# Grouped attention in one block: operands selected on TensorE, maxima's rows written by GpSimd, the late mixes copied by VectorE

## The edit

The two blocks become one. The stacking DMAs and the way of the queries through DRAM are gone. TensorE selects the operand rows by a product with a 0/1 matrix that GpSimd builds (`pick`), and ScalarE copies the results to `q_op` and `k_op`, with 64 rows for each group and two groups in one tile. The order of the groups is `ORDER`. The maxima are split before they are turned; ScalarE copies the turned rows, and GpSimd multiplies them by a head mask into `q_op` (of the first group ScalarE writes them itself). From the sixth group on (`BY_VECTOR = 5`) VectorE and not ScalarE copies the mix. LEAD goes from 14 to 9. Only the core of the diff is shown; the waits that follow from it are left out.

```diff
-COPIES = 4
-OPERAND = 96
...
+ROWS, MAX_ROW = 64, 32
+PRODUCTS = ((0, 0, 0), (1, 0, 1), (3, 1, 0))
 EARLY = 2
-STACKED_EARLY = 2
+KEY_PICKS = ((0, 0), (0, 1), (1, 0), (1, 1), (0, 2), (1, 2), (0, 3), (1, 3))
+ORDER = (0, 2, 1, 3, 4, 6, 5, 7)
+def op_rows(g):
+    return slice(ROWS * (g % 2), ROWS * (g % 2) + ROWS)
...
+    pick = sb("pick", [P, 2, 4, 2, P], F32R)
+    ones_col = sb("ones_col", [P, 1])
+    own_head = sb("own_head", [P, PER])
+    bank_a, bank_b = [*core.banks], [scope.enter_context(nc.psum_tensor(f"g_b{i}", [P, HALF], F32)) for i in range(4)]
+    out_ps, q_ps, v_ps = bank_b[0:2], bank_b[2], bank_b[3]
+    pick_ps = [v_ps, q_ps, v_ps, q_ps, v_ps, q_ps] + [bank_a[3], q_ps] * 3
+    S_ps, mix_ps = bank_a[0:3], bank_a[3]
+    E_ps, turn_ps = bank_b[0:3], bank_b[3]
...
+    BY_VECTOR = 5
+    LEAD, PICK_AT = 9, (0, 1, 3, 5, 6)
+    SLOTS = 3 * QUAD
+    MIX_LAG, TURN_LAG, MAX_LAG = 2, 6, 5
+    EXPS = GROUPS * UNITS
+    first_scores = [(n, j, 0) for n in range(EARLY) for j in range(PER)]
+    FIRST = len(first_scores)
+    scores = first_scores + [(n, j, h) for n in range(GROUPS) for j in range(PER) for h in range(2) if n >= EARLY or h]
+    ended = [max(m for m, (g, _, _) in enumerate(scores) if g == n) + 1 for n in range(GROUPS)]
...
+    max_rows = lambda g: slice(ROWS * (g % 2) + MAX_ROW, ROWS * (g % 2) + MAX_ROW + 2 * PER)
+    max_step = lambda n: ended[n] + (MAX_LAG if n else 3)
+    max_exp = lambda n: max_step(n) - FIRST - LEAD
+    mix_step = lambda n: FIRST + LEAD + UNITS * (n + 1) + MIX_LAG + TURN_LAG
...
-            sp.wait_ge(q_lo_ready, dk)
-            spill_queries(sp, b)
-            stack_queries(sp, b)
-            sp.wait_ge(lo_ready, 1)
-            for g in range(EARLY):
-                stack_keys(sp, b, g, tokens(0), b["k_first"][g])
-            sp.wait_ge(lo_ready, 2)
-            for g in range(STACKED_EARLY):
-                stack_keys(sp, b, g, tokens(1), b["k_stacked"][g])
...
-            link(pool.memset(b["q_op"][64:OPERAND].bitcast(F32), 0.0))
-            pool.memset(b["k_op"][64:OPERAND].bitcast(F32), 1.0).then_inc(op_ready, 1)
-            pool.wait_ge(op_ready, 1)
-            link(pool.memset(b["v"][:, :, :, DH:], 0.0))
-            link(pool.memset(b["v"][:, :, :, DH:DH + 1], 1.0))
...
+            link(pool.memset(ones_col[:, :], 0.0))
+            for half in range(2):
+                a = ROWS * half + MAX_ROW
+                link(pool.memset(ones_col[a:a + DH, :], 1.0))
+            link(pool.memset(pick[:, :, :, :, :].bitcast(F32), 0.0))
+            v = pick[:, :, :, :, :].rearrange("p w j r (h c e) -> p w j r h c e", h=2, e=DH)
+            for n, (r, qp, kp) in enumerate(PRODUCTS):
+                pool.tensor_copy(v[:, 0, :, qp, :, r, :],
+                                 core.ident[:, :].rearrange("p (h j e) -> p j h e", h=2, e=DH)).then_inc(pick_ready, 1)
+                pool.wait_ge(pick_ready, 2 * n + 1)
+                pool.tensor_copy(v[:, 1, :, kp, :, r, :],
+                                 core.ident[:, :].rearrange("p (j h e) -> p j h e", h=2, e=DH)).then_inc(pick_ready, 1)
+                pool.wait_ge(pick_ready, 2 * n + 2)
+            link(pool.memset(values[:, :, :, DH:], 0.0))
+            link(pool.memset(values[:, :, :, DH:DH + 1], 1.0))
+            for half in range(2):
+                a = ROWS * half + MAX_ROW
+                link(pool.tensor_tensor(own_head[a:a + 2 * PER, :], core.ident[a:a + 2 * PER, a:a + PER],
+                                        core.ident[a:a + 2 * PER, a + PER:a + 2 * PER], ALU.add))
+            pool.sem_inc(sel_ready, 1)
+            pool.wait_ge(ob_loaded, 16)
+            pool.tensor_tensor(core.x[:, OWN, :], core.x[:, OWN, :], ob_row[:, :], ALU.add).then_inc(x_biased, 1)
+            pool.wait_ge(x_biased, 1)
+            for n in range(1, GROUPS):
+                g = ORDER[n]
+                rows_at = max_rows(g)
+                pool.wait_ge(max_copied, n)
+                pool.wait_ge(max_row_ready, n)
+                pool.tensor_tensor(q_op[rows_at, :, g // 2, :],
+                                   turned_max[rows_at, n % 2, :].unsqueeze(1).broadcast_to([2 * PER, PER, P]),
+                                   bcast(own_head[rows_at, :], P), ALU.mult).then_inc(max_row_ready, 1)
...
+            def pick_queries(j):
+                if j == 0:
+                    pe.wait_ge(pick_ready, 6)
+                    pe.wait_ge(q_lo_ready, dk)
+                if j >= 2:
+                    pe.wait_ge(op_ready, j - 1)
+                bank = pick_ps[j]
+                for part, q in enumerate((qT_hi, qT_lo)):
+                    last = pe.matmul(bank[:, :], pick[:, 0, j, part, :], q[:, :, :].rearrange("p m t -> p (m t)"),
+                                     start=(part == 0), stop=(part == 1))
+                last.then_inc(picked, 1)
...
+            def pick_keys(i):
+                h, p = KEY_PICKS[i]
+                pe.wait_ge(lo_ready, h + 1)
+                pe.wait_ge(op_ready, 4 + i - 1)
+                for part, k in enumerate((kT_hi, kT_lo)):
+                    last = pe.matmul(pick_ps[4 + i][:, :], pick[:, 1, p, part, :], k[:, tokens(h)],
+                                     start=(part == 0), stop=(part == 1))
+                last.then_inc(picked, 1)
...
+                          k_op[op_rows(g), g // 2, tokens(h)], start=True, stop=True).then_inc(scored, 1)
...
+                pe.matmul(turn_ps[max_rows(ORDER[n]), 0:P], max_parts[:, n % 2, :, :].bitcast(F32).rearrange("p r j -> p (r j)"),
+                          core.ident[:, :], start=True, stop=True, skip_group_check=True).then_inc(max_turned, 1)
...
+                          k_op[op_rows(g), g // 2, u * P:(u + 1) * P], q_op[op_rows(g), :, g // 2, :],
+                          start=True, stop=True).then_inc(keyed, 1)
...
+            keep_running(pe, core, q_ps, 3)
+            project_queries()
+            project(0)
+            pick_queries(0)
+            pick_queries(1)
+            ln.tensor_turn(pe, 4)
+            ln.tensor_turn(pe, 5)
+            project(1)
+            ln.tensor_turn(pe, 6)
+            ln.tensor_turn(pe, 7)
+            pick_queries(2)
+            pick_queries(3)
+            pick_keys(0)
+            pick_keys(1)
+            project(2, ((0,), (1,), (2,), ()))
+            pe.wait_ge(op_ready, 5)
+            turn_values(0)
+            score(3)
+            project(3, ((4,), (5,), (), ()), lambda: pick_keys(2))
+            score(6)
+            score(7)
             for t in range(EXPS + LEAD):
-                if t < len(scores):
-                    score(t)
+                m = t + FIRST
+                if m < len(scores):
+                    score(m)
+                if t < LEAD:
+                    keep_running(pe, core, E_ps[0], 0 if t in PICK_AT else 1)
+                if t in PICK_AT:
+                    pick_keys(3 + PICK_AT.index(t))
+                if t == 1:
...
+            def picked_out(n):
+                act.wait_ge(picked, n + 1)
+                bank = pick_ps[n]
+                if n < 4:
+                    act.copy(q_op[:, n, :, :].rearrange("p g t -> p (g t)"), bank[:, :]).then_inc(op_ready, 1)
+                else:
+                    if n == 4:
+                        act.wait_ge(pick_ready, 6)
+                    h, p = KEY_PICKS[n - 4]
+                    act.activation(k_op[:, p, tokens(h)], bank[:, :], ACT.Identity,
+                                   bias=ones_col[:, 0:1]).then_inc(op_ready, 1)
+            def max_row_out(n):
+                act.wait_ge(max_turned, n + 1)
+                g = ORDER[n]
+                if n:
+                    if n >= 3:
+                        act.wait_ge(max_row_ready, n - 1)
+                    act.copy(turned_max[max_rows(g), n % 2, :], turn_ps[max_rows(g), 0:P]).then_inc(max_copied, 1)
+                    return
+                act.wait_ge(sel_ready, 1)
+                for j in range(PER):
+                    last = act.activation(q_op[max_rows(g), j, g // 2, :], turn_ps[max_rows(g), 0:P], ACT.Copy,
+                                          scale=own_head[max_rows(g), j:j + 1])
+                last.then_inc(max_row_ready, 1)
...
+            unit(0)
+            picked_out(0)
+            picked_out(1)
+            ln.scalar_hi(act, 4)
+            ln.scalar_hi(act, 5)
+            unit(1)
+            ln.scalar_hi(act, 6)
+            ln.scalar_hi(act, 7)
+            for n in range(2, 6):
+                picked_out(n)
+            unit(2)
+            picked_out(6)
+            unit(3)
+            for n in range(7, 12):
+                picked_out(n)
+            for n in range(GROUPS):
+                if max_exp(n) < 0:
+                    max_row_out(n)
             for e in range(EXPS):
+                for n in range(GROUPS):
+                    if e == max_exp(n):
+                        max_row_out(n)
...
-            def maxima_hi(n):
-                dve.wait_ge(max_turned, n + 1)
```

(165 more changed lines are left out.)

295 lines of the change are left out of this document (75 added, 220 removed).

## The program it belongs to

```python
def softermax(x, axis=-1):
    m = jnp.max(x, axis=axis, keepdims=True)
    p = jnp.exp2(x - m)
    return p / jnp.sum(p, axis=axis, keepdims=True)
q = (x @ q_w.T + q_b).reshape(B, S, NUM_HEADS, HEAD_DIM).transpose(0, 2, 1, 3)
k = (x @ k_w.T + k_b).reshape(B, S, NUM_KV_HEADS, HEAD_DIM).transpose(0, 2, 1, 3)
v = (x @ v_w.T + v_b).reshape(B, S, NUM_KV_HEADS, HEAD_DIM).transpose(0, 2, 1, 3)
k = jnp.repeat(k, GROUP_SIZE, axis=1)
v = jnp.repeat(v, GROUP_SIZE, axis=1)
scale = 1.0 / math.sqrt(HEAD_DIM)
attn = jnp.einsum('bhqd,bhkd->bhqk', q, k * scale)
attn = softermax(attn, axis=-1)
out = jnp.einsum('bhqk,bhkd->bhqd', attn, v)
```

## Baseline

| what | value |
|---|---|
| median of the runs | 444.12 us |
| profiled execution | 445.47 us; span of its slowest core 443.7 us |
| spans of the eight cores | 438.6 to 443.7 us, mean granted clock 0.966 to 0.980 |
| busy: TensorE, VectorE, ScalarE, GpSimd | 90%, 59%, 42%, 27% of the span |
| the two grouped-attention blocks | about 312.8 to 413.9 us of the span |

### Its profile

One profiled execution on the slowest core, in us unless ns is written; L12 is line 12 of the kernel. 1 busy time (PEld: TensorE's weight loads), 2 busy tenths in 40 slices (PEclk: granted clock), 3 DMA queues, 4 the chain that ended last, 5 costly groups with the idle time before them and its releaser, 6 DMA issues. The chain is left out here.

```text
span 443.7 us, 6276 instructions; the slowest of 8 cores (438.6 to 443.7 us)
## 1 busy us (share of the span) xinstructions
PE 399.6 (90%) x2188; PEld 289.7 (65%) x2188; DVE 259.9 (59%) x738; ACT 184.1 (42%) x501; POOL 121.0 (27%) x110
## 2 busy tenths in 40 slices
PE   0799999989999988787899999999977899999896
PEld 0588777856777766566688788877865555543552
DVE  3856411986667757759751534555782898971240
ACT  0712011058777776734621222332220236778220
POOL 0744601814333332209643000000750021120000
PEclk9999999989999999998999999999996959999999
DMA  7950000930000000005000000000393252000000
GB/s 205 311 175 0 0 1 0 269 124 0 2 2 1 2 1 1 1 1 143 0 0 1 1 1 1 0 1 0 119 106 37 54 98 42 2 1 2 1 1 24
DMA packets 14304, 19.24 MB, mean 43 GB/s; under 512 B 2288, under 2 KB 9008, under 8 KB 14272
## 3 DMA queue, kind: packets, MB, share of 16 engines
q1 hardware_dynamic: 13440, 18.24, 16.6%
q10 hardware_dynamic: 320, 0.56, 0.4%
q0 software_dynamic: 512, 0.03, 0.1%
HBM read 15.91 MB, written 0.79 MB: 38 GB/s over the span
## 5 line engine op out<-in xcount | busy, mean ns | idle before, releaser
L615 ACT ACTIVATE a_prob<-a_prob,a_neg_max 128x128 f32<-128x128 f32 x128 | 49.8, 391 | 35.9 <-DVE a_neg_max L680 35.9
L504 POOL TENSOR_TENSOR a_prob<-a_prob,a_row_inv 128x512 f32<-128x512 f32 x32 | 33.3, 1040 | 65.9 <-DVE a_row_inv L687 65.9
L1526 ACT ACTIVATE g_prob<-g_E 128x512 f32<-128x512 f32 x64 | 35.1, 605 | 21.0 <-PE g_E L1473 20.8
L1175 DVE TENSOR_REDUCE b_neg_part<-g_S 128x1 f32<-128x512 f32 x56 | 36.5, 681 | 5.3 <-PE g_S L1171 5.0
L979 ACT COPY f_h_sb<-f_up 128x512 f32<-128x512 f32 x16 | 9.4, 588 | 53.7 <-PE f_up L28 53.7
L680 DVE CUSTOM_DVE_ANT_0 a_prob<-bank,a_mask 128x128 f32<-128x128 f32 x128 | 29.2, 285 | 4.2 <-PE bank L532 4.2
L26 PE MATMUL c_conv<-c_ln_xT_hi,conv_lo 128*128 128x512 f32 x72 | 30.0, 417 | 0.9 <-DVE c_ln_xT_lo L210 0.9
L27 PE MATMUL c_conv<-c_ln_xT_lo,conv_hi 128*128 128x512 f32 x72 | 29.3, 407 | 0.0
L28 PE MATMUL c_conv<-c_ln_xT_hi,conv_hi 128*128 128x512 f32 x72 | 29.3, 407 | 0.0
L1171 PE MATMUL g_S<-b_k_op,b_q_op 96*128 96x512 f32 x56 | 26.6, 498 | 1.1 <-DVE b_neg_part L1175 0.5
L1473 PE MATMUL g_E<-b_q_op,b_k_op 96*128 96x512 f32 x64 | 26.6, 444 | 0.8 <-ACT g_prob L1526 0.4
(11 more groups left out here) (290 smaller groups left out, 980.5 us busy)
## 6 DMA issues: line engine op xcount, KB each, us to landing
raw<-in_conv_w SPq DMA_DIRECT2D x3, 768.0 KB, 13.3
raw<-in_AT SPq DMA_DIRECT2D x1, 2048.0 KB, 12.6
raw<-in_Bm SPq DMA_DIRECT2D x1, 2048.0 KB, 17.5
x<-in_x SPq DMA_DIRECT2D x6, 256.0 KB, 13.1
gqa_raw<-in_qwT SPq DMA_DIRECT2D x1, 1024.0 KB, 7.3
b_ow<-in_owT SPq DMA_DIRECT2D x1, 1024.0 KB, 5.9
b_q_op<-q_dram SPq DMA_DIRECT2D x4, 256.0 KB, 9.4
b_k_op<-b_kT_hi SPq DMA_DIRECT2D x12, 64.0 KB, 2.3
```

Source lines behind the costliest of these rows:

```text
L504: pool.tensor_tensor(p, p, bcast(row_inv[:, n, :], P), ALU.mult).then_inc(prob_ready, 1)
L615: last = act.activation(p, p, ACT.Exp, bias=neg_max[:, n, j:j + 1], scale=-1.0, accum_out=row_sum[:, n, j:j + 1])
L1175: return dve.tensor_reduce(b["neg_part"][:, g, j, h:h + 1], bank[:, :], AX_X, ALU.max, negate=True)
L1526: act.activation(prob[:, e % SLOTS, :], E_ps[e % RING][:, :], ACT.Exp, scale=SCALE).then_inc(exp_ready, 1)
```

## Expected

Operand hand-over, then the pace of scores and maxima, was taken to bound the kernel where the change acts. Gains of 11 + 0.7 + 3.3 + 1 = 16 us, less 2 for waits, gave 444.1 - 14 = 430 us, range 423 to 437.

## On the chip

New time over old: 0.9718, so faster.

The changed kernel takes 432.03 us (median of 4 runs, 431.21 to 432.59), before 444.5 us on the same chip: ratio 0.9718, 95% interval 0.9692 to 0.9743, or 12.5 us less. The forecast was 430 us (423 to 437).

A forecast was written before the change was run, and what follows sets the result against it.

The forecast's parts named there:

- The ninth maximum: After the operand hand-over, with no block boundary: should start at about 340 us, 11 us earlier than 351.03.
- The 56 maxima behind it: From the ninth maximum to the last merge: 44 us kept, against 44.7 before; small merge added, two copies per group lost.
- Five fewer exponentials after the last maximum: Tail after the last maximum: exponentials lag 9 steps, not 14, saving 3.3 us at 5.36 us for eight.
- ScalarE sets the last pace: Final exponentials: ScalarE sets their pace, so giving its 0.58 us mix copies to VectorE saves about 1 us.
- 2 us off for waits in the chain of selections: Operand selections on TensorE: 2 us deducted from the 16 us gain for waits in this new chain.
- The clock: Half projection before the second block's first maximum: ran at granted clock 0.58; with scores inside, to take about 4 us.
- The strongest rival: Selections 4 us later, GpSimd's row products stalling eight groups 2 us each: 450 us; slower by over 0.5%: chance 0.04.

## Looking back

### Why the prediction came out right, and which steps of it missed

The time was forecast at 430 us and measured at 432.03; before it was 444.5. The largest cause that was shown alone is that the operands no longer come by DMA. Before, the queries were spilled to DRAM and stacked back and the keys stacked by transfers, and TensorE waited for them with the first score. With all these transfers and their waits left out of the old kernel, on constant operands, the ninth maximum of the scores (the first of the old second block) came 5.7 us earlier and the end of the attention 5.3 us; with GpSimd's long fill moved as well it was 7.1 and 6.3. The fill moved alone gave 0.6 us at the end, though VectorE's two normalisations fell from 8.0 to 2.9 us: TensorE then waited 4.8 us for DMA and not 3.1. Of the 5.7 us about 3.0 are the wait itself and 2.7 go with the lower clock: on two cores of the old kernel that were at the full clock from 335 to 345 us the ninth maximum came at 34.0 and 34.2 us, against a median of 37.2, and without the transfers it came at 31.0 us on the cores at the full clock. The second cause was not in the forecast: pairs of products on different halves of TensorE's rows, worth 5.3 us against the same kernel without them.

That the total came so close is in part luck: the forecast took 14 us off, the stretches below gave 9.3 + 1.8 + 2.7 = 13.8 us, and inside them terms that it lacked cancelled.

- **The ninth maximum, forecast 11 us earlier.** Measured 9.3 us as the median over the cores. Right in kind, 1.7 us too large, and 1.0 of it comes from the core it was read from: the slowest core's ninth maximum came 38.2 us after the start of the attention where the median was 37.2, and on the two profiled slowest cores the gain is 10.3 us. Of the 9.3, the old kernel without transfers and with a moved fill shows 7.1; the other 2.1 belong to the new order of the work and the missing block boundary together and were not separated.
- **The 56 maxima behind it, forecast 44 us and not 44.7.** From the ninth maximum to the last merge (where VectorE joins the last group's maxima) it was 45.1 us before and 43.3 after. The number nearly holds; the reason does not. The forecast priced the shorter lag only where it gives back, after the last maximum. But with the exponentials 9 steps behind the scores and not 14, five more of the scoring steps carry an exponent product too. At the full clock the stretch from the first exponential to the last merge takes 33.4 us in the old kernel (with filler products that keep the clock up), 38.8 in the changed kernel with the groups in their natural order, which takes nearly all pairs away, and 33.4 in the changed kernel as it is. So what the lag costs here, 5.4 us together with whatever else is new in these steps, the pairs give back. The old kernel without fillers took 35.3; the 1.9 us between go with the lower clock. The sum had none of the three. What it gave to take the maxima's rows off DMA was not tried alone.
- **Five fewer exponentials after the last maximum, forecast 3.3 us.** The stretch from the last merge to the next block went from 18.7 us to 16.0, by 2.7. With the lag alone put back to 14 it took 19.4, so five steps are 3.4 us, as forecast, and the changed kernel's last steps are slightly dearer than the old ones; ScalarE has a new copy of 0.26 us in the last full period, that of the turned maxima.
- **ScalarE sets the last pace, so VectorE's copies save about 1 us.** This step failed. With all copies of the mix back on ScalarE the changed kernel's end came 0.3 us later, and its best run took 431.0 us, no more than with VectorE's copies. Eight exponentials took 5.79 us with ScalarE's copy and 5.52 with VectorE's, against 5.36 before the change. ScalarE already waited for TensorE's product twice in a period of the old kernel (0.19 and 0.37 us), and twice in the changed one with its copy (0.19 and 0.57): an engine that waits in every period does not set its pace alone.
- **2 us off for waits in the chain of selections.** The cost shows mostly as time of TensorE and not as waits, of which TensorE's timeline has 0.19 and 0.52 us ahead of selections. Five of the twelve selections stand in the steps ahead of the first exponential. One took 0.66 us of TensorE there (from 340.39 us to the next score at 341.05), so five are about 3.3 us by estimate. From the ninth maximum to the first exponential it takes 10.0 us with a lag of 9 steps, where it took 9.8 with 14: the five steps that the lag saves there are used up. It was not tried what the selections cost alone.
- **The clock.** The forecast named the low clock of the half projection, inside its 11 us, and gave no term to the second stretch of it, where all eight cores of the old kernel were at a granted clock of 0.50 between 355 and 360 us. In the old kernel, filler products where TensorE waits gave 3.2 us (ratio 0.9928, 0.9884 to 0.9972) with no other change, 1.9 of it in that second stretch. On the slowest core of the changed kernel the granted clock stays at the 2.4 GHz level from 312 to 350 us. This gain overlaps with that of the transfers, since it is in part their waits that the fillers hide; the two are not to be added.
- **The strongest rival**, GpSimd's row products stalling each group by 2 us, did not appear: with a product of 1.04 us in each group, the exponent products wait 0.8 us in all, and for the exponentials.

The Trainium skill, "TensorE: Matmul & The Clock Gate", section "Part 3: Packing small matmuls — row/col tiling", says that small products on different row groups of the array run at the same time. The traces agree: two products of 64 rows, one in each half, start at 368.93 us both, and the order of the groups that puts them in different halves is worth 5.3 us. The Trainium skill, "GPSIMD Engine Reference", section "1. Specifications", lists GpSimd's SBUF interfaces as shared with VectorE. The traces agree there too: two normalisations took 8.04 us beside a fill of 6.93 us, and 2.94 beside a fill of 1.81 and one of the values' fills.

The median span fell by 13.8 us, as the marks do, and the device time by 12.5: it is that of the slowest core. In the profiled executions the changed kernel's slowest core began the attention 3.0 us behind the median core, the old kernel's 1.7, and it had a granted clock of 0.83 from 350 to 360 us, a dip that cores 0, 1 and 4 did not have.

### What to carry to other kernels

When a lag between two passes is shortened, price both ends: the steps that leave the tail enter the stretch before it, and may cost there what they save. Before an engine is called the pace of a periodic stretch, look for its idle time inside one period; if it waits for another engine each time, relieving it gives only a part, here 0.3 us of a forecast 1. Before a gain is put down to a wait, compare cores at the same granted clock: of the 5.7 us that the transfers cost up to the ninth maximum, 3.0 were the wait and the rest the lower clock. And where operands need only 64 rows, the order in which two interleaved passes visit the two halves is a term of its own, 0.12 us of a 0.83 us step here.

### What the runs showed of the hardware that was not expected

Two fp32r products of 64 rows and 512 columns, into different banks, start within 0.01 us of each other in 35 of 36 pairs when their rows are in different halves, and at least 0.22 us apart, mostly 0.23 to 0.34, when they are in the same half. A normalisation on VectorE (0.53 us alone) that meets a fill on GpSimd ended about 0.3 us after the end of that fill, with fills of 1.1, 1.8 and 6.9 us. And a wait cost more than its length: the visible wait for the keys was 3.1 us, but the ninth maximum moved by 5.7 us when the transfers were gone; between cores at the full clock it moved by 3.0, and the rest was time at the lower clock.
